# Attention weights split for all groups at once in the prologue, FFN weights prepared during the first row's four steps

### Which function is being tuned?

```python
def fp4_linear(x, w):
    return jnp.einsum('bsk,nk->bsn', fp4_quant_dequant(x), fp4_quant_dequant(w))

x = x + attention(_layernorm(x), W_in, b_in, W_out, b_out)
h = jax.nn.silu(fp4_linear(_layernorm(x), w_gate)) * fp4_linear(_layernorm(x), w_up)
x = x + fp4_linear(h, w_down)
```

### What was edited?

The raw attention weights of all four groups are loaded at once, and their parts go to buffers of their own; VectorE takes over the low parts of the q and k weights from GpSimd. The first group's q and k weights are split straight into the tile that the first projection reads. The FFN's weights become eight units, two to a step of the first row: each is loaded into `h`, quantised in slots 6 to 10 or 22 to 26, transposed and split in the slots behind. Unit 0 is loaded in the prologue, odd units behind the load of `w_in` in the middle of a step, later even ones behind `w_out` at its end. The loop over the first row's first three steps is unrolled.

```diff
+FW0 = (6, 22)
+FW_CHAIN = ((0, 1), (2, 3), (4, 5), (6, 7), (8,))
+FW_TILE = len(FW_CHAIN)
+FW_UNITS = 2 * G
+FW_ROUND = [0, 1, 2, 3, 4, 5, 6, 8, 10]
...
+                self.weights = not (ffn or first)
...
-            with eng.Fori(0, G - 1) as g:
+            for g in range(G - 1):
...
+        def fw_load(u):
+
+            if u < 6:
+                k = u % 3
+                return h[:, 0:2 * D].rearrange("p (r d) -> p r d", d=D), (wg, wu)[u // 3][2 * k * P:(2 * k + 2) * P, :].rearrange("(r p) d -> p r d", p=P)
+            return h[:, :], wd[(u - 6) * P:(u - 5) * P, :]
...
+        def fw_part(slot):
+
+            for m in range(2):
+                if slot - FW0[m] in (FW_TILE, FW_TILE + 1):
+                    yield m, slot - FW0[m] - FW_TILE
...
         def raw_group(g):
 
-            raw = (v, resid)[g % 2][:, :, :].rearrange("p t c -> p (t c)")
+            raw = arena[:, 2048 * g:2048 * (g + 1)]
...
+        def split_group(g):
+
+            y, q, k, l = (t.bitcast(F32).rearrange("p a t -> p (a t)") for t in (y0[:, :, :], qs[:, 2:4, :], kh[:, 2:4, :], kl[:, 2:4, :]))
+            r, w = (t[:, :, :].rearrange("p t c -> p (t c)") for t in (resid, v))
+            o = hqT[:, :, :, :].bitcast(F32).rearrange("p a k c -> p (a k c)")
+            places = ((w_in_words.rearrange("p a k c -> p (a k c)"), y[:, 0:1024], y[:, 1024:2048], r[:, 0:1024]),
+                      (q[:, 0:1024], q[:, 1024:2048], k[:, 0:1024], k[:, 1024:2048]),
+                      (l[:, 0:1024], l[:, 1024:2048], w[:, 0:1024], w[:, 1024:2048]),
+                      (y[:, 0:1024], y[:, 1024:2048], r[:, 1024:2048], o[:, 0:1024]))[g]
...
+            def fw_start(u):
+                if u > 0:
+                    sp.wait_ge(fw_tr, FW_ROUND[u])
+                    settle(sp)
+                dst, src = fw_load(u)
+                sp.dma_start(dst, src).then_inc(fw_in, 16)
 
             for k in range(LN_CHUNKS):
                 ln_load(0, k)
...
             for g in range(G):
-                if g >= 2:
-                    sp.wait_ge(wsplit_lo, g - 1)
                 win_raw, wout_raw = raw_group(g)
...
+                sp.dma_start(win_raw, win[g]).then_inc(wraw_in[g], 16)
+                sp.dma_start(wout_raw, wout[g]).then_inc(wraw_in[g], 16)
+            fw_start(0)
             for half in range(2):
                 sp.wait_ge(ln_tr, 2 * (half + 1))
                 table_load(half)
-            sp.wait_ge(wsplit_out, 64 * G)
-            w_in_load(0, 0)
+            store_split(0)
+            store_split(1)
+            place(0, 0, 0)
+            sp.wait_ge(wsplit_out[0], 64)
+            sp.wait_ge(qk_mm, 4)
+            w_in_load(1, 0)
             w_v_load(0)
             w_out_load(0)
-            for half in range(2):
-                place(0, 0, half)
-            sp.wait_ge(qk_mm, 4)
-            w_in_load(1, 0)
+            store_split(2)
+            place(0, 0, 1)
+            store_split(3)
+            sp.dma_start(bout_t, bout.rearrange("p (e q) -> p e q", e=2)).then_inc(bout_in, 16)
+            for g in range(1, G):
+                sp.wait_ge(wsplit_out[g], 64)
+            resid_load(0)
...
                 w_in_load(1, (s.g + 1) % G)
+                if s.weights:
+                    fw_start(2 * s.g + 1)
...
                 w_out_load((s.g + 1) % G)
+                if s.weights and not s.last:
+                    fw_start(2 * s.g + 2)
...
+                if k == 0 and first:
+                    pe.wait_ge(wsplit_lo_qk, 1)
+                elif k == 0:
+                    pe.wait_ge(w_in_ok, 16 * q)
...
             for k in range(4):
-                qk_piece(0, k, 0)
+                qk_piece(0, k, 0, first=True)
             pe.wait_ge(rope_mul, 4)
 
+            def fw(s, slot):
+                for m, at in fw_part(slot):
+                    u = 2 * s.g + m
+                    r = FW_ROUND[u] + at
+                    if r < FW_ROUND[u + 1]:
+                        if at == 0:
+                            pe.wait_ge(fw_q, u + 1)
+                            pe.wait_ge(v_ok, 4 * s.n + 4)
+                        if r > 0:
+                            pe.wait_ge(fw_lo, r)
+                        for j in range(4 if at == 0 else 2):
+                            mm = pe.transpose(ps[:, 7, j * P:(j + 1) * P], h[:, (4 * at + j) * P:(4 * at + j + 1) * P], identf[:, :])
+                        mm.then_inc(fw_tr, 1)
...
+            def split_stored(s):
+                if s.start:
+                    for g in range(G):
+                        act.wait_ge(wsplit_out[g], 64)
+
             def v_part(s, k):
+                if k == 0:
+                    split_stored(s)
...
+            def group_part(g, vo):
+
+                (win_raw, wout_raw), (win_parts, wv_part, wout_parts) = raw_group(g), split_group(g)
+                if not vo:
+                    act.wait_ge(wraw_in[g], 32)
+                    if g == 3:
+                        act.wait_ge(wsplit_out[0], 64)
+                    for p in range(2):
+                        a = act.copy(win_parts[p][:, 0].bitcast(F32R), win_raw[:, p, :, 0:QW])
+                    a.then_inc(wsplit_hi, 1)
+                else:
+                    act.copy(by_pair(wv_part[:, 0]).bitcast(F32R), win_raw[:, :, :, QW:PW])
+                    act.copy(wout_parts[:, 0].bitcast(F32R), wout_raw).then_inc(wsplit_hi, 1)
 
             for k in range(LN_CHUNKS):
                 ln_part(0, k, ps[:, 4 + k, :])
...
+            def group_part(g):
+                (win_raw, _), (win_parts, _, _) = raw_group(g), split_group(g)
+                dve.wait_ge(wsplit_hi, 2 * g + 1)
+                for p in range(2):
+                    a = dve.tensor_tensor(win_parts[p][:, 1].bitcast(F32R), win_raw[:, p, :, 0:QW], win_parts[p][:, 0], ALU.subtract)
+                a.then_inc(wsplit_lo_qk, 1)
+
             for k in range(LN_CHUNKS):
                 ln_stats(0, k)
                 ln_norm(0, k)
+                if k == 2:
+                    group_part(0)
             for k in range(LN_CHUNKS):
                 ln_part(0, k, ps[:, 4 + k, :])
...
+            group_part(1)
             for half in range(2):
                 dve.wait_ge(table_in[half], 32)
-            for k in range(4):
-                rope(0, 0, 0, k, ps[:, qk_bank(k), :])
+                for k in range(2 * half, 2 * half + 2):
+                    rope(0, 0, 0, k, ps[:, qk_bank(k), :])
+                group_part(2 + half)
             dve.memset(rinv[:, 0:1], 0.0).then_inc(proj_add, 4)
 
+            def fw(s, slot):
+                for m, at in fw_part(slot):
+                    u = 2 * s.g + m
+                    r = FW_ROUND[u] + at
+                    if r < FW_ROUND[u + 1]:
+                        dve.wait_ge(fw_hi, r + 1)
+                        for dst, src in fw_tiles(u, at):
+                            a = dve.tensor_tensor(dst(1), src, dst(0).bitcast(F32), ALU.subtract)
+                        a.then_inc(fw_lo, 1)
+
+            def fw_chain(s, slot):
+                for m in range(2):
+                    u = 2 * s.g + m
+                    if not 0 <= slot - FW0[m] < FW_TILE:
+                        continue
+                    w = 2 * D if u < 6 else FF
+                    ops = quantise_ops(h[:, 0:w], w // BLK, qtmp[:, 0:w], *(a[:, 0:w // BLK] for a in streams[0].scales))
+                    for k in FW_CHAIN[slot - FW0[m]]:
+                        if k == 0:
+                            dve.wait_ge(fw_in, 16 * (u + 1))
+                        else:
+                            dve.wait_ge(fw_link, (Q_OPS - 1) * u + k)
+                        ops[k]().then_inc(fw_link if k < Q_OPS - 1 else fw_q, 1)
...
+            def group_part(g):
+                (win_raw, wout_raw), (_, wv_part, wout_parts) = raw_group(g), split_group(g)
+                pool.wait_ge(wsplit_hi, 2 * g + 2)
+                pool.tensor_tensor(by_pair(wv_part[:, 1]).bitcast(F32R), win_raw[:, :, :, QW:PW], by_pair(wv_part[:, 0]), ALU.subtract)
+                pool.tensor_tensor(wout_parts[:, 1].bitcast(F32R), wout_raw, wout_parts[:, 0], ALU.subtract).then_inc(wsplit_lo_vo, 1)
+
             for k in range(LN_CHUNKS):
                 ln_power(0, k)
...
+            group_part(0)
+            group_part(1)
             for half in range(2):
                 for ab in range(2):
                     rotate(0, half, ab)
                 for ab in range(2):
                     rope_part(0, half, ab)
+                group_part(2 + half)
```

More of the change, by code:

```diff
@@ L220, in seq_program @@
         consts_in = sem("consts_in")
-        wraw_in = [sem(f"wraw_in{k}") for k in range(2)]
+        wraw_in = [sem(f"wraw_in{g}") for g in range(G)]
         wsplit_hi = sem("wsplit_hi")
-        wsplit_lo = sem("wsplit_lo")
-        wsplit_out = sem("wsplit_out")
-        fw_in = [sem(f"fw_in{k}") for k in range(3)]
+        wsplit_lo_qk = sem("wsplit_lo_qk")
+        wsplit_lo_vo = sem("wsplit_lo_vo")
```

(98 more changed lines are left out.)

### What did one profiled run look like?

How to read it: one execution, slowest core, us unless ns; L and a number is a source line. 1 busy time by engine, 2 the same in 40 slices (tenths; PEclk the granted TensorE clock), 3 DMA queues, 4 the chain that set the end, 5 groups by cost and what they waited for, 6 DMA issues and landing times.

```text
span 3840.4 us, 76848 instructions
## 1 busy us (share of the span) xinstructions
PE 3188.9 (83%) x21879; PEld 2597.5 (68%) x21879; DVE 2560.6 (67%) x5119; ACT 1934.1 (50%) x4782; POOL 1765.6 (46%) x1960
## 2 busy tenths in 40 slices
PE   1588888888889888888888888988888888988865
PEld 1466667776777667777677676777667777767654
DVE  6344556767666777677676676667767667676767
ACT  1355555555555445555555555555555554555431
POOL 3344544445444544544444454444444454445431
PEclk8799999999999999999999989999999999999987
DMA  5333442223333333223322333323332333332320
GB/s 202 80 96 87 110 113 78 73 78 104 96 83 93 82 94 96 80 74 107 101 75 77 91 89 102 93 78 84 97 96 75 82 101 98 83 85 80 89 73 17
DMA packets 226593, 345.15 MB, mean 90 GB/s; under 512 B 56656, under 2 KB 101712, under 8 KB 226384
## 3 DMA queue, kind: packets, MB, share of 16 engines
q1 hardware_dynamic: 226384, 342.60, 32.5%
HBM read 112.73 MB, written 25.17 MB: 36 GB/s over the span
## 4 chain that ended last, share of the span: by engine, by line
PE 47%; DVE 26%; issue 12%; POOL 5%; ACT 4%; SPq 3%; DMA 1%; DVEq 1%; ACTq 1%; POOLq 0%
PE ps L719 9%; PE ps L736 8%; PE ps L616 8%; PE ps L618 7%; PE ps L617 7%; DVE nmax L1018 7%; DVE rot L984 4%; PE ps L703 4%; PE ps L704 4%; POOL arena L1177 2%; DVE fstats L939 2%; ACT arena L877 2%; DVE h L949 2%; DVE qtmp L1055 1%; DVE qtmp L947 1%
## 5 line engine op out<-in xcount | busy, mean ns | idle before, releaser
L1177 POOL TENSOR_SCALAR arena<-arena,rinv 128x128 f32<-128x128 f32 (+7 forms) x1029 | 775.7, 754 | 1764.5 <-DVE rinv L1026 1763.1
L854 ACT ACTIVATE arena<-ps,nmax 128x128 f32<-128x128 f32 (+7 forms) x1029 | 765.7, 744 | 1400.0 <-DVE nmax L1018 1394.8
L1018 DVE TENSOR_REDUCE nmax<-ps 128x1 f32<-128x128 f32 (+7 forms) x1029 | 770.5, 749 | 549.7 <-PE ps L706 542.2
L719 PE MATMUL ps<-identf,arena 128*128 128x128 f32 x4612 | 744.4, 287 | 233.3 <-POOL arena L1177 125.7
L877 ACT COPY arena<-ps 128x512 f32<-128x512 f32 (+3 forms) x1539 | 693.4, 485 | 122.4 <-PE ps L736 91.4
L719 PEld LDWEIGHTS ps<-identf,arena 128*128 128x128 f32 x4612 | 506.7, 144 | 334.9 <-issue 162.5
L703 PE MATMUL ps<-kh,qs 128*128 128x384 f32 (+5 forms) x1541 | 567.9, 370 | 105.5 <-ACT v L830 70.6
L736 PE MATMUL ps<-arena,v 128*64 128x256 f32 (+1 forms) x5120 | 555.6, 363 | 0.0
L704 PE MATMUL ps<-kl,qs 128*128 128x384 f32 (+5 forms) x1541 | 538.6, 351 | 0.0
L736 PEld LDWEIGHTS ps<-arena,v 128*64 128x64 f32 x5120 | 345.2, 137 | 165.6 <-issue 0.5
L1163 POOL TENSOR_TENSOR rot<-rot 128x512 f32<-128x512 f32 x263 | 358.1, 1362 | 111.4 <-DVE rot L984 111.4
(11 more groups left out here) (210 smaller groups left out, 6230.5 us busy)
## 6 DMA issues: line engine op xcount, KB each, us to landing
qs<-rot SPq DMA_DIRECT2D x1040, 64.0 KB, 2.0
kh<-rot SPq DMA_DIRECT2D x1040, 64.0 KB, 2.0
kl<-rot SPq DMA_DIRECT2D x1040, 64.0 KB, 2.0
w_in<-win_split SPq DMA_DIRECT2D x66, 512.0 KB, 3.7
w_v<-wv_split SPq DMA_DIRECT2D x33, 512.0 KB, 3.2
w_out<-wout_split SPq DMA_DIRECT2D x33, 512.0 KB, 3.9
resid<-in_x SPq DMA_DIRECT2D x9, 1024.0 KB, 5.6
mid<-resid SPq DMA_DIRECT2D x32, 256.0 KB, 2.3
```

What stands on the lines that cost most here:

```text
L719: mm = pe.transpose(ps[:, 4 + tg % 2, j * P:(j + 1) * P], prob(u, (j0 + j) * P, P), identf[:, :])
L854: act.activation(prob(u, 0, w).rearrange("p (c k) -> p c k", k=chunk), src, ACT.Exp, bias=nmax[:, u % STATS:u % STATS + 1], scale=1.0, acc ...
L1018: dve.tensor_reduce(nmax[:, u % STATS:u % STATS + 1], ps[:, b0:b0 + w // chunk, 0:chunk], axis=AX.XY, op=ALU.max, negate=True).then_inc(ma ...
L1177: pool.tensor_scalar(pr, pr, rinv[:, u % STATS:u % STATS + 1], 1.0, ALU.mult, ALU.mult).then_inc(prob_ok, 1)
```

### How long did it take before?

| what | value |
|---|---|
| median of 3 runs | 3840.79 us (3839.21 to 3840.81) |
| profiled execution, its own time | 3842.21 us |
| its span | 3840.4 us |
| PE busy | 3188.9 us (83%) |
| DVE busy | 2560.6 us (67%) |
| ACT busy | 1934.1 us (50%) |
| POOL busy | 1765.6 us (46%) |
| first fortieth of the span (96 us), PE, DVE, ACT, POOL in tenths | 1, 6, 1, 3 |

### Faster or slower?

Slower: a run takes 0.93% more time than it did.

| kernel | median, us | profiled execution, us | its span, us |
|---|---|---|---|
| before | 3840.0 (3838.57 to 3840.81) | 3842.21 | 3840.4 |
| changed | 3876.98 (3873.16 to 3879.54) | 3873.16 | 3871.4 |

The ratio is 1.0093, 95% interval 1.008 to 1.0106: slower by 37 us. The profiled execution before is none of the four behind its median.

The account below looks back on a forecast made before the run. The prediction took the prologue's serial chain before the first projection and the first row's four steps, where slots couple all engines, to decide: 3841 - 73 + 84 + 16 + 5 = 3873 us, range 3832 to 3900.

Parts of the forecast that it names:

- The stall: First row's four steps: VectorE waits some 25 us each for the odd unit's load; 21 us net a step, 84 in all.
- TensorE's slower restart: First row, behind the four waits: TensorE restarts at a lower granted clock, about 5 us more.
- The prologue's gain: Prologue: first projection near 22 us instead of 96.58, then an unchanged 59.5 us to the first V copy; gain 72 to 75 us.
- The weight work in the steps: First row: about 45 us of VectorE quantising plus transposes and splits, partly in idle time; 4 us a step, 16 in all.
- The way to the other side: First row: engines run ahead, later placement waits vanish, stall costs 8 us a step instead of 21; about 3815 us; faster 0.14.

### Why was the prediction right, and which terms were off?

The main cause of the slowdown: in each of the first row's four steps one of the two blocks of FFN weights of that step, the odd unit, is loaded in the middle of the step, and its load was put behind 24 placement transfers (those that move the rotated q and k) in SyncE's in-order queue. VectorE asks for the unit before those placements can even begin: in the first step it asked at 122.8 us, and the first placement was issued at 127.30. VectorE waited 98.3 us for these loads over four steps and held all engines. With that load alone moved ahead of the placements, and nothing else changed, the kernel took 3787.02 us instead of 3876.98, which is 90.0 us less, and 55.2 us under the kernel before, which took 3842.21 in the set of that run and 3840.0 in the set of the changed kernel.

- The forecast was 3873 us, slower, with a chance of 0.74 for slower; measured were 3876.98 us. Direction and main cause held. Two terms were off and nearly made up for each other, so that the total came within 4 us is in part luck.
- The stall. Forecast: some 25 us of standing still in each of four steps, 21 of them net, 84 in all and 5 more for TensorE's slower restart, 89 us. Measured: waits of 23.9 to 24.4 us as the longest of each weight, 98.3 us in all, and 90.0 us given back when they were taken away (88.8 by the length of the four steps). This step held. With VectorE's quantising of these units begun five slots later, and their loads left in place, 53.7 us of waits were left and the kernel took 3836.05 us: each us of wait costs about 0.9 to 1.0 us. The restart is in that figure. Behind one wait TensorE had a granted clock of 0.50 from 147 to 152 us; over the four steps it was busy 345.23 us at a mean clock of 0.87, and 338.24 us at 0.95 with the load moved ahead, for nearly the same number of matmuls. These 7.0 us are an estimate of the restarts (forecast 5), which no run took out alone.
- The prologue's gain. Forecast: a gain of 72 to 75 us, 73 in the sum, since the stretch from the first projection to the first copy of V, early in the first step, was kept at its old 59.5 us. Measured: 80.5 us (156.1 to 75.6). The first projection came at 21.42, as forecast near 22; the stretch behind it shrank to 54.2 us, and that is where this term was mis-sized. In the old order the second load of the q and k weights (`w_in`) stood behind both halves of the placements; the new order puts it between them, so the next projections had their weights when the second half was being placed. From the issue of the last placement to the first copy of V it took 17.2 us before (138.88 to 156.1) and 8.1 us after (67.55 to 75.6), as the rows of that placement show, before and after. That the reordering made the 5.3 us is read from these rows and wasn't tried alone.

```profile
138.88 0.59 SPq L483 DMA_DIRECT2D kl<-rot  x1
```

```profile
67.55 0.59 SPq L510 DMA_DIRECT2D kl<-rot  x1
```

- The weight work in the steps. Forecast: 16 us for quantising, transposes and splits. Measured, with the load moved ahead in both kernels: the four steps took 404.0 us with the quantising and 386.4 without it, so 17.6 us are the quantising alone (13.7 us of the whole kernel's median). The 386.4 us are still 8.1 more than before the change. Together 25.7 us, so this term was too small by 10. What of the 8.1 belongs to transposes and splits, and what to loads or the unrolled loop, stays open; TensorE's extra work there, 7.4 us, is about that size.
- Sum: -80.5 + 88.8 + 17.6 + 8.1 = +34.0 us at the start of row 1, against a forecast of +32 and a measured median of +37.0. That the terms add up to 34.0 proves nothing, as each of them is a difference of row lengths or start times and all cancel but the first and the last. The terms' errors, 7.5 us too little gain and 9.7 us too little work, cancelled to about 2.
- The way to the other side, that most of the stall is absorbed and the time is about 3815 us, didn't come: the engines, whose stages lie two score units apart, ran on only from 122.8 to about 127 us in a wait that ended at 146.75, and about nine tenths of the waits were given back when the load was moved.

### What carries over to other kernels?

A transfer that is added to an in-order queue needs two times read from the old trace: when its consumer asks, and when the queue gets to its place. If what stands ahead of it in the queue is released only about when the consumer asks, the whole batch (here 24 issues, some 15 us) can become a stall of all engines, as it did here, though VectorE was busy for only 66% of the changed kernel's span. Put such a load ahead of the batch, as soon as its buffer is free; before moving the consumer to later slots instead, read how long these slots are (here five took 12.3 us, and half of a wait of 24 us stayed).

### What did the runs show of the hardware?

After a wait in which TensorE worked for 0.41 us of 20, its granted clock was 0.50 from 147 to 152 us, 0.87 to 157 and 1.00 behind that. The time of VectorE's subtraction in the quantising, `h` less `qtmp`, goes with what GpSimd does beside it. With 128x512 elements it took 0.69 us in the first step of the changed kernel, where GpSimd was idle until 157.84:

```profile
156.04 0.69 DVE L1013 TENSOR_TENSOR h<-h,qtmp 128x512 f32<-128x512 f32 x1
...
157.84 1.09 POOL L1265 TENSOR_SCALAR arena<-arena,rinv 128x640 f32<-128x640 f32 x1 [3.87 <-DVE rinv L1091]
```

With the odd units' quantising begun five slots later it took 1.38 us, beside one of GpSimd's scalings of the softmax rows:

```profile
161.28 1.30 POOL L1265 TENSOR_SCALAR arena<-arena,rinv 128x896 f32<-128x896 f32 x1 [5.19 <-DVE rinv L1091]
...
161.74 1.38 DVE L1013 TENSOR_TENSOR h<-h,qtmp 128x512 f32<-128x512 f32 x1
```

In the first row of the changed kernel, of this one and of the one with the load moved ahead, there are 24 such subtractions. The eight with GpSimd idle took 0.69 us (0.89 for 128x704), and the sixteen that overlap a scaling took 1.17 to 1.38 us (1.37 to 1.58). No run moved GpSimd's work alone, so this is what the traces show together and no proven cause.
